# First attention layer: the value products of two head pairs side by side in one PSUM bank, copied, turned back and scaled four heads at a time

**Trace summary.** The page is one execution under the profiler, slowest core; times in us unless marked ns, Lnnn a source line. Parts: engine busy times, 40 slices in busy tenths (PEclk is TensorE's granted clock), DMA queues, the critical chain, the costliest instruction groups (busy, mean ns, idle before and its releaser), DMA issues.

```text
span 4478.4 us, 133217 instructions
## 1 busy us (share of the span) xinstructions
PE 4336.5 (97%) x48414; PEld 3830.7 (86%) x48414; DVE 3051.2 (68%) x5894; ACT 3135.5 (70%) x5898; POOL 1208.4 (27%) x1275
## 2 busy tenths in 40 slices
PE   8999999999999999999999999999999999999998
PEld 7987889878898788887888878888788887888887
DVE  5647966479664896647966488664886648866487
ACT  5837968379673796738967389673886738877388
POOL 5324310243102431034310343112430124301243
PEclk9999999999999999999999999999999999999999
DMA  6513122131220312303123031230311312113121
GB/s 201 177 70 87 46 71 86 51 87 46 71 103 34 94 39 71 123 22 85 49 62 136 16 80 59 55 131 19 78 61 52 131 25 71 62 52 131 34 68 56
DMA packets 106466, 334.99 MB, mean 75 GB/s; under 512 B 20336, under 2 KB 38896, under 8 KB 102384
## 3 DMA queue, kind: packets, MB, share of 16 engines
q1 hardware_dynamic: 91296, 281.67, 19.6%
q0 software_dynamic: 14544, 44.86, 3.9%
HBM read 233.26 MB, written 30.28 MB: 59 GB/s over the span
## 4 chain that ended last, share of the span: by engine, by line
PE 43%; issue 42%; POOL 7%; DVE 3%; ACT 2%; DMA 2%; SPq 1%; POOLq 0%; DVEq 0%; ACTq 0%
PE ps L1282 15%; PE ps L1326 9%; PE ps L1192 8%; PE ps L1133 3%; PE ps L1135 3%; PE ps L1134 3%; POOL stat L557 2%; DMA arena<-stg 1%; POOL O L837 1%; POOL X L822 1%; POOL X L833 1%; POOL stat L555 1%; PE ps L1212 1%; PE ps L1241 1%; ACT arena L444 1%
## 5 line engine op out<-in xcount | busy, mean ns | idle before, releaser
L969 ACT ACTIVATE T<-T,nmax 128x1024 f32<-128x1024 f32 x1264 | 1458.6, 1158 | 84.9 <-DVE nmax L1083 84.9
L1083 DVE CUSTOM_DVE_ANT_0 T<-ps,A 128x1024 f32<-128x1024 f32 x1184 | 1413.0, 1220 | 137.1 <-PE ps L1212 134.7
L961 ACT COPY PT<-ps 128x512 f32<-128x512 f32 x1280 | 745.6, 583 | 201.7 <-PE ps L1241 123.6
L1326 PE MATMUL ps<-PT,V 128*48 128x128 f32 (+1 forms) x20480 | 875.5, 274 | 0.0
L1326 PEld LDWEIGHTS ps<-PT,V 128*48 128x48 f32 (+1 forms) x20480 | 758.6, 115 | 84.8 <-issue 65.1
L1282 PE MATMUL ps<-ident,T 128*128 128x128 f32 x6016 | 795.1, 275 | 4.7 <-ACT PT L961 4.3
L1282 PEld LDWEIGHTS ps<-ident,T 128*128 128x128 f32 x6016 | 690.1, 141 | 120.7 <-issue 39.0
L555 POOL TENSOR_TENSOR stat<-stat,small 128x1 f32<-128x1 f32 x256 | 69.5, 272 | 2348.4 <-ACT V L977 1733.1
L1097 DVE COPY PT<-ps 128x512 f32<-128x512 f32 x832 | 571.6, 687 | 117.5 <-PE ps L1282 109.4
L1192 PE MATMUL ps<-arena 96*128 96x512 f32 x1536 | 552.7, 441 | 23.3 <-DVE nmax L1083 20.8
L1212 PE MATMUL ps<-arena 48*128 48x512 f32 x3072 | 451.4, 414 | 2.5 <-issue 2.5
(11 more groups left out here) (130 smaller groups left out, 7114.0 us busy)
## 6 DMA issues: line engine op xcount, KB each, us to landing
arena<-split_ff SPq DMA_DIRECT2D x96, 768.0 KB, 15.3
A<-in_adj SPq DMA_DIRECT2D x120, 512.0 KB, 3.6
wqk<-split_qk SPq DMA_DIRECT2D x96, 384.0 KB, 4.8
wv<-split_v SPq DMA_DIRECT2D x16, 1152.0 KB, 6.9
arena<-stg SPq DMA_DIRECT2D x120, 128.0 KB, 5.4
X<-in_x SPq DMA_DIRECT2D x72, 192.0 KB, 3.6
out<-O SPq DMA_DIRECT2D x64, 192.0 KB, 1.9
arena<-stg SPq DMA_DIRECT2D x160, 64.0 KB, 3.0
```

The lines of the kernel that those rows point to most:

```text
L961: nc.scalar.copy(*pt_half(l, i, 0)).then_inc(pt_evacA, 1)
L969: nc.scalar.activation(t_slot(l, s), t_slot(l, s), ACT.Exp, bias=nmax[:, t, h:h + 1], scale=-1.0, accum_out=rsum[:, t, h:h + 1]).then_inc( ...
L1083: nc.vector.tensor_tensor_reduce(t_slot(l, s).rearrange("p (a n) -> p a n", a=2), ps[:, 2 * (s % 2):2 * (s % 2) + 2, :], adj_rows(l, t).re ...
L1326: mm = pe.matmul(ps[j * vc:j * vc + HD[l], 7, 0:P], V[:, k, v_cols(l, s2 % HEADS[l])], PT[:, pt_slot(s2), k, :], start=(k == 0), stop=(k = ...
```

**Old kernel.**

- median of 3 runs: 4476.5 us (4474.64 to 4479.59)
- time of the profiled execution: 4480.87 us
- span in its profile: 4478.4 us
- granted TensorE clock, mean: 0.994 of full speed
- PE busy: 4336.5 us (97%)
- DVE busy: 3051.2 us (68%)
- ACT busy: 3135.5 us (70%)
- half transposes back (L1225 on PE): 512, median 240 ns
- copies to `OT` (L942 on ACT): 448, median 247 ns
- scalings (L1063 on DVE): 448, of which 256 in the first layer

**Computes.**

```python
# first layer: b, n, d = 8, 1024, 384; h = 8 heads, dh = 48
q = split_heads(x @ wq + bq)
k = split_heads(x @ wk + bk)
v = split_heads(x @ wv + bv)
scores = jnp.einsum('bhqd,bhkd->bhqk', q, k) * scaling
scores = scores + attn_bias[:, None, :, :]
attn = jax.nn.softmax(scores, axis=-1)
ctx = jnp.einsum('bhij,bhjd->bhid', attn, v)
ctx = ctx.transpose(0, 2, 1, 3).reshape(b, n, d)
...
```

**Modification.** In the first layer a turn now covers four heads (two pairs). The products of an even pair go to columns 0 to 127 of bank 7 and those of an odd pair to columns 128 to 255. Every fourth step ScalarE copies 256 columns at once into the whole of `OT`, TensorE turns them back with four half transposes (two on the lower rows, then, after a semaphore, two on the upper), and VectorE scales 192 columns and has taken four reciprocals in one instruction. `OT` was two buffers that took turns, and is now one of twice the size in this layer. The second layer already worked four heads at a time; only the counts of its semaphores change.

```diff
--- before.py
+++ after.py
@@ -42,6 +42,11 @@
 GROUPS = [STEPS[l] // GROUP[l] for l in (0, 1)]
 GROUP0 = [0, GROUPS[0]]
 NGROUP = sum(GROUPS)
+
+TURN = 4
+TURNS = [s // TURN for s in STEPS]
+TURN0 = [0, TURNS[0]]
+NTURN = sum(TURNS)
 QK = 2 * KT
 
 
@@ -389,8 +394,8 @@
         def v_cols(layer, h):
             return slice(h * HD[layer], (h + 1) * HD[layer])
 
-        def last_of_group(layer, s):
-            return s < STEPS[layer] and s % GROUP[layer] == GROUP[layer] - 1
+        def last_of_turn(layer, s):
+            return s < STEPS[layer] and s % TURN == TURN - 1
 
 
         def wait_alone(eng, sem_, value):
@@ -518,8 +523,8 @@
 
         def copied_at(l, i):
 
-            G = GROUP[l]
-            return i // G - 1 if G < i < STEPS[l] + G and i % G == G - 1 else None
+            at = i - (2 * TURN - 1 if l == 1 else TURN + 1)
+            return at // TURN if at % TURN == 0 and 0 <= at < STEPS[l] else None
 
         def scaled_at(l, i):
 
@@ -869,7 +874,7 @@
                         mask(t)
                     if t >= 2:
 
-                        pool.wait_ge(norm_done, b * NGROUP + GROUP0[1] + (t - 1) * (HEADS[1] // GROUP[1]))
+                        pool.wait_ge(norm_done, b * NTURN + TURN0[1] + (t - 1) * (HEADS[1] // TURN))
                         nc.gpsimd.tensor_tensor(O[:, t - 2, :], O[:, t - 2, :], X[:, t - 2, :], ALU.add).then_inc(x_free, 1)
                         pool.wait_ge(var_ready, b * 2 * QT + QT + t - 1)
                         inverse_root(pool, b, 3 * QT + t - 1, stat[:, t - 2, 11:12], epsl,
@@ -936,10 +941,12 @@
                     for i in range(-2, n + GROUP[l] + 2):
                         g = copied_at(l, i)
                         if g is not None:
-                            act.wait_ge(pv_ready, b * NGROUP + GROUP0[l] + g + 1)
-                            if g >= 2:
-                                act.wait_ge(ob_ready, b * NGROUP + GROUP0[l] + g - 1)
-                            nc.scalar.copy(OT[:, g % 2, :], ps[:, 7, 0:P]).then_inc(ot_evac, 1)
+                            pairs = TURN // GROUP[l]
+                            act.wait_ge(pv_ready, b * NGROUP + GROUP0[l] + pairs * (g + 1))
+                            if g >= 2 // pairs:
+                                act.wait_ge(ob_ready, b * NTURN + TURN0[l] + g + 1 - 2 // pairs)
+                            dst = OT[:].rearrange("p a q -> p (a q)")[:, 0:2 * P] if l == 0 else OT[:, g % 2, :]
+                            nc.scalar.copy(dst, ps[:, 7, 0:pairs * P]).then_inc(ot_evac, 1)
                         if i == n:
 
                             for k in range(KT):
@@ -1057,13 +1064,13 @@
                         g = scaled_at(l, i)
                         if g is not None:
 
-                            t, h0 = g * G // HEADS[l], g * G % HEADS[l]
-                            dve.wait_ge(recip_ready, b * NGROUP + GROUP0[l] + g + 1)
-                            dve.wait_ge(ob_ready, b * NGROUP + GROUP0[l] + g + 1)
+                            t, h0 = g * TURN // HEADS[l], g * TURN % HEADS[l]
+                            dve.wait_ge(recip_ready, b * NTURN + TURN0[l] + g + 1)
+                            dve.wait_ge(ob_ready, b * NTURN + TURN0[l] + g + 1)
                             nc.vector.tensor_tensor(
-                                O[:, t, h0 * hd:(h0 + G) * hd].rearrange("p (h d) -> p h d", h=G),
-                                ps[:, 7, 0:P].rearrange("p (h d) -> p h d", h=G)[:, :, 0:hd],
-                                rsum[:, t, h0:h0 + G].unsqueeze(2).to_broadcast([P, G, hd]),
+                                O[:, t, h0 * hd:(h0 + TURN) * hd].rearrange("p (h d) -> p h d", h=TURN),
+                                ps[:, 7, 0:TURN * vc].rearrange("p (h d) -> p h d", h=TURN)[:, :, 0:hd],
+                                rsum[:, t, h0:h0 + TURN].unsqueeze(2).to_broadcast([P, TURN, hd]),
                                 ALU.mult).then_inc(norm_done, 1)
                         for s in scores_at(l, i):
                             t, h = s // HEADS[l], s % HEADS[l]
@@ -1103,11 +1110,10 @@
                                 else:
                                     lo_unit(dve, b, 2, k)
                         last = i - 1 - l
-                        if last >= 0 and last_of_group(l, last):
-                            g = last // G
-                            t, h0 = g * G // HEADS[l], g * G % HEADS[l]
+                        if last >= 0 and last_of_turn(l, last):
+                            t, h0 = last // HEADS[l], last % HEADS[l] + 1 - TURN
                             dve.wait_ge(exp_ready, b * NSTEP + STEP0[l] + last + 1)
-                            nc.vector.reciprocal(rsum[:, t, h0:h0 + G], rsum[:, t, h0:h0 + G]).then_inc(recip_ready, 1)
+                            nc.vector.reciprocal(rsum[:, t, h0:h0 + TURN], rsum[:, t, h0:h0 + TURN]).then_inc(recip_ready, 1)
                         if l == 1 and i in (n + 3, n + 5):
                             lo_unit(dve, b, 2, KT + (i - n - 1) // 2 - 1)
                         if l == 1:
@@ -1219,10 +1225,12 @@
 
                 at = slice(64 * j, 64 * j + 64)
                 if j == 0:
-                    wait_alone(pe, ot_evac, b * NGROUP + g + 1)
+                    wait_alone(pe, ot_evac, b * NTURN + g + 1)
                 else:
-                    wait_alone(pe, ob_half, b * GROUPS[0] + g + 1)
-                pe.transpose(ps[:, 7, at], OT[at, g % 2, :], ident[at, at]).then_inc((ob_half, ob_ready)[j], 1)
+                    wait_alone(pe, ob_half, b * TURNS[0] + g + 1)
+                for a in range(2):
+                    mm = pe.transpose(ps[:, 7, a * P + 64 * j:a * P + 64 * j + 64], OT[at, a, :], ident[at, at])
+                mm.then_inc((ob_half, ob_ready)[j], 1)
 
             def turn_step(b, i):
 
@@ -1293,14 +1301,14 @@
                                     pair_scores(b, s, c)
                         elif g is not None:
 
-                            pe.wait_ge(ot_evac, b * NGROUP + GROUP0[l] + g + 1)
+                            pe.wait_ge(ot_evac, b * NTURN + TURN0[l] + g + 1)
                             pe.transpose(ps[:, 7, 0:P], OT[:, g % 2, :], ident[:]).then_inc(ob_ready, 1)
                         if i == n:
 
 
                             pe.wait_ge(sum_ready, b * NSTEP + STEP0[l] + n)
                             if l == 0:
-                                pe.wait_ge(norm_done, b * NGROUP + GROUPS[0] // NC)
+                                pe.wait_ge(norm_done, b * NTURN + TURNS[0] // NC)
                             for k in range(KT):
                                 if l == 0:
                                     transposed_unit(pe, k)
@@ -1315,21 +1323,23 @@
                             pe.wait_ge(pt_evacA, b * NSTEP + STEP0[l] + (g + 1) * G)
                             for by in range(2):
                                 wait_evac_b(pe, b, l, (g + 1) * G, by)
-                            if g >= 1:
-
-                                pe.wait_ge(norm_done, b * NGROUP + GROUP0[l] + g)
+                            pairs = TURN // G
+                            if g >= pairs:
+
+                                pe.wait_ge(norm_done, b * NTURN + TURN0[l] + g // pairs)
                             else:
                                 pe.wait_ge(proj_done, b * 2 * PROJ + (l + 1) * PROJ)
+                            at = g % pairs * P
                             for k in range(QT):
                                 for j in range(G):
                                     s2 = g * G + j
-                                    mm = pe.matmul(ps[j * vc:j * vc + HD[l], 7, 0:P],
+                                    mm = pe.matmul(ps[j * vc:j * vc + HD[l], 7, at:at + P],
                                                    V[:, k, v_cols(l, s2 % HEADS[l])],
                                                    PT[:, pt_slot(s2), k, :], start=(k == 0), stop=(k == QT - 1))
                             mm.then_inc(pv_ready, 1)
 
                     def last_banks_read():
-                        pe.wait_ge(norm_done, b * NGROUP + GROUP0[l] + GROUPS[l])
+                        pe.wait_ge(norm_done, b * NTURN + TURN0[l] + TURNS[l])
 
                     if l == 1:
                         last_banks_read()
```

**Estimate beforehand.** The prediction took TensorE to bound the first layer's attention: 4476.5 us, less 26 us (0.20 us for two periods, 128 times), plus 13 us of waiting at turns, gives about 4464 us, between 4448 and 4478.

**Effect.** About level: a run takes 0.23% less time than it did.

| | before | after |
|---|---|---|
| median | 4476.59 us (11 runs, 4472.43 to 4479.59) | 4465.34 us (11 runs, 4461.49 to 4473.79) |
| ratio, 95% interval | | 0.9977 [0.9969, 0.9986] |
| span in the profile | 4478.4 us | 4462.2 us |
| PE busy | 4336.5 us | 4323.0 us |
| DVE busy | 3051.2 us | 3023.3 us |

The change saves 11 us, 0.23%; the interval goes from 0.14% to 0.31%. ScalarE and VectorE lose 19 and 28 us of work. TensorE, which bounds the stage, gains far less than the 0.33 us that each of 128 turns took.

A forecast was written before the change was run, and what follows sets the result against it.

The forecast's parts named there:

- TensorE sets the pace of the stage: First layer's attention: TensorE is busy without a gap, 4.80 us for two steps, 256 such periods.
- A turn of one pair costs 0.34 us: TensorE, each period before the change: first half transpose 0.14 us, second about 0.20 us, together 0.34 us.
- Two more half transposes cost 0.14 us a turn: TensorE, in every second period: two added half transposes, following one another on the same row half, at 0.07 us each.
- TensorE stands 0.1 us more at each turn: TensorE waits for ScalarE's longer copy to OT some 0.1 us at each of 128 turns, giving 13 us back.
- nearly late: ScalarE's copy to OT before the change: it ended at 711.06 for a turn at 711.21.
- The sum: Whole kernel: 4476.5 us less 26 us of turn work plus 13 us of waiting, about 4464 us.
- faster by over 0.2%: Whole kernel: the outcome that the change gains more than 0.2%, given a chance of 0.60.
- within 0.2%: Whole kernel: the outcome that the time stays within 0.2% of before, given a chance of 0.32.
- The strongest way to the other side: Scores, maximum, exponential, longer copy take all 0.20 us and 0.05 more at 128 turns: about 4483 us; slower by over 0.2%: 0.08.

**Why the prediction was right, with two of its terms off.**

The main cause, outright: in the first layer's attention TensorE has no slack, and the change takes 0.33 us of turn work off it in every second period of two steps, but 0.27 of those 0.33 us come back at the turns that are left. 0.21 us of them come from TensorE's wait for ScalarE's longer and later copy to OT: the turn's first load starts 0.75 us behind the first load of the transposes of `T`, and before it was 0.54. The other 0.06 us are the two added half transposes. The wait was tested from both sides. With the first pair's columns copied two steps earlier, so that a copy of 128 columns and not of 256 stands ahead of the turn, the kernel took 4451.0 us (0.9932 of the kernel before), and with the turns behind the scores 4446.94 us (0.9922), while the change as it is had 0.9973 and 0.9977 in two comparisons. With one more copy ahead of the turn it took 4490.58 us (1.0022).

- **TensorE sets the pace of the stage.** Right. The stage became shorter by 1.2 to 1.7 us in each graph, nearly 12 us in all, against 11.25 us between the medians. With two of the four half transposes left out, a turn was 0.06 us shorter and the kernel 8.0 us faster, so what is taken off TensorE arrives in the time. With two scalings and two reciprocals in the place of the merged ones on VectorE the kernel took 4462.89 us (0.9960), not slower than the change, and with two copies for each turn on ScalarE, the first of them early, it was faster, so the relief of neither engine is on the path.
- **A turn of one pair costs 0.34 us.** Right: a period of two steps takes 4.79 us with it and 4.46 us without. The split was not: the first half transpose was put at 0.14 us and the second at 0.20. From the transposes of `T` to the scores it is 0.70 us with a turn and 0.49 without, 0.21 us for the first, and that leaves 0.12 us for the second. About 0.05 of the 0.21 us was already a wait: the turn's load started 0.54 us behind the transposes, 0.12 us after the copy to OT had ended, where a load that waits for nothing starts at 0.49.
- **Two more half transposes cost 0.14 us a turn.** Mis-sized: they measured 0.06 us. With them left out the kernel took 4458.05 us beside 4466.07 us with them, 8.0 us over 128 turns. The one on the lower rows moved the scores by nothing that shows (they start 0.92 us behind the transposes of `T` without it and 0.91 with it), and the one on the upper rows cost the 0.06 us. The first two are the dear ones, 0.33 us ahead of the scores; with the turns behind the scores all four cost 0.19 us beside a gap of 0.24 us that stands ahead of the value products.
- **TensorE stands 0.1 us more at each turn.** Right in kind, too small by half. The turn's load starts 0.21 us later than before, and the gap that shows ahead of it is 0.18 us. The copy's length was foreseen (0.12 us more; it takes 0.35 us and not 0.24). Two things were not. The prediction had the copy "nearly late", with 0.15 us between its end and the turn; but TensorE's load comes 0.11 to 0.12 us behind the end of the copy in every turn of the steady periods, before and after, so the copy was already late by 0.05 us and there was no slack. And ScalarE was to give up all of its 0.29 us wait for VectorE's maximum, so that the copy would fall only 0.05 us further behind TensorE; in a period with a turn 0.18 us of that wait are left, and the copy starts 0.10 us later against TensorE's transposes. Nor do the forecast's own figures, 0.05 and 0.12 us against a slack of 0.15, add up to the 0.1 us: it was a guess between them.
- **The sum.** 0.34 - 0.14 - 0.10 = 0.10 us a turn was forecast; 0.33 - 0.06 - 0.21 = 0.06 us is what the steady periods show, 8 us over 128 turns. The two errors, 0.08 and 0.11 us, had opposite signs and largely cancelled. The rest of the 11 us lies in the stage too, but not in its steady periods: the first period with a turn of a graph took 5.24 us or more before, and the one in its place has no turn and is 0.47 to 0.65 us shorter, where a turn is worth 0.33; that is about 2 us over eight graphs as an estimate. The sum had no such term, and it brought the time closer to the forecast. So 4464 us was forecast and 4465.34 us came partly by luck, and the terms deserve less trust than the time. The gain of 0.23%, between 0.14 and 0.31, lies on the 0.2% that the chances were given for, so it does not decide between "faster by over 0.2%" and "within 0.2%".
- **The strongest way to the other side** was that the chain over maximum, exponential and the longer copy takes more than the change gives. That chain does reach TensorE: one more copy of 0.25 us made the kernel slower than before, with a gap of 0.40 us at the turn. In the change the chain takes back 0.21 us, and the kernel stays ahead by 0.06 us a turn; had the two added half transposes cost 0.14 us, nothing of the gain in the steady periods would be left.

The Trainium skill, "VectorE: DVE Perf Modes", in its section on the TRN2 errata, has a ScalarE instruction from PSUM to SBUF cost a fixed 172 cycles and one for each column at 1.2 GHz; an estimate by that page is 0.25 us for 128 columns and 0.36 us for 256. This trace agrees with 0.24 and 0.35 us: a merged copy is cheaper than two, and later than one. The Trainium skill, "Perfetto Trace Analysis", section "Optimizing Scalar/DVE Operations", says: "If Scalar/Vector aren't saturated, but are causing bubbles on other engines, breaking up instructions may allow work to be completed sooner." The run with the copy broken in two agrees: 0.9932 of the kernel before, against 0.9973 with one merged copy.

**What to carry to other kernels.**

When small instructions of several rounds are merged into one, ask which engine waits for the merged one: its work falls, but its end comes later than the end of a short one would. Copy early what is ready early, and leave only the last piece on the way to the engine that sets the pace. A wait that stands ahead of long independent work is better put behind that work, until the next reader (here the value products) becomes the one that waits. And take a cost on a pipelined engine from the distance of two starts with it and without it, not from the length of its record.

**What was not expected of the hardware.**

- The record of a half transpose is 0.22 to 0.24 us long, yet two more of them in a turn made the period only 0.06 us longer: nothing for the one on the lower rows, 0.06 us for the one on the upper rows. Why the two differ is open.
- TensorE's first load behind a wait for ScalarE's copy started 0.11 to 0.12 us after the end of that copy, with a copy of 128 columns as with one of 256.
- Two copies in a row on ScalarE start 0.20 us apart where each record is 0.25 us or more, so a dose of one copy is worth about 0.2 us.
- A gap of 0.18 us ahead of the turn's load, which ends 0.11 us behind ScalarE's copy, is called "issue" by the profile. At 0.40 us the load's gap is still "issue", and it is the idle time of the matmul behind it that is put down to ScalarE, 128 times and 40.5 us. In the kernel before, the wait of about 0.05 us shows as no gap at all.
